# Graph layer on 8 cores: the row transfers of the first two far panels go to the head of the queue

**Profile.** How to read it: one execution, slowest core, us unless ns; L and a number is a source line. 1 busy time by engine, 2 the same in 40 slices (tenths; PEclk the granted TensorE clock), 3 DMA queues, 4 the chain that set the end, 5 groups by cost and what they waited for, 6 DMA issues and landing times.

```text
span 829.3 us, 3153 instructions; the slowest of 8 cores (825.8 to 829.3 us)
## 1 busy us (share of the span) xinstructions
PE 358.1 (43%) x612; PEld 155.0 (19%) x612; DVE 283.2 (34%) x195; ACT 256.2 (31%) x307; POOL 192.9 (23%) x136
## 2 busy tenths in 40 slices
PE   0205343354434352524325353536253433359875
PEld 0102111111111111202112111112121111124354
DVE  0244233333333333323333333333232333334354
ACT  0033232333333332323333333333232333353344
POOL 0894212121212112121212121221212121230001
PEclk9956658665677677775766677666776586869998
DMA  8999999999999999999999999999999999999992
GB/s 263 335 342 345 344 339 344 344 349 342 345 348 337 345 348 341 346 345 343 344 341 345 343 350 341 345 340 349 340 352 342 343 341 343 347 343 347 347 335 108
DMA packets 25940, 278.48 MB, mean 336 GB/s; under 512 B 2880, under 2 KB 3008, under 8 KB 11328
## 3 DMA queue, kind: packets, MB, share of 16 engines
q1 hardware_dynamic: 25488, 277.49, 97.4%
q10 hardware_dynamic: 432, 0.79, 0.4%
HBM read 277.22 MB, written 1.05 MB: 336 GB/s over the span
## 4 chain that ended last, share of the span: by engine, by line
DMA 87%; DVE 8%; SPq 3%; PE 1%; issue 1%; POOLq 0%; ACT 0%; POOL 0%; DVEq 0%; ACTq 0%
DMA row_ring<-rows 87%; DVE sums L350 7%; SPq L206 2%; PE ps L470 1%; SPq L219 1%; POOLq L90 0%; POOL rstd L280 0%; SPq L211 0%; DVEq L349 0%; ACT res L329 0%; SPq L218 0%; DVE stats L386 0%; ACT tail_y L304 0%; ACT row_ring L294 0%; DVE mean_var L388 0%
## 5 line engine op out<-in xcount | busy, mean ns | idle before, releaser
L423 PE MATMUL ps<-col_ring 128*128 128x512 f32 x424 | 300.9, 876 | 429.3 <-ACT col_ring L304 429.3
L350 DVE TENSOR_REDUCE sums<-row_ring 128x1 f32<-128x2048 f32 (+2 forms) x115 | 256.5, 2230 | 498.3 <-DMA row_ring<-rows 498.1
L294 ACT ACTIVATE row_ring<-row_ring 128x2048 f32<-128x2048 f32 (+2 forms) x115 | 214.5, 1865 | 512.4 <-DMA row_ring<-rows 512.2
L245 POOL TENSOR_TENSOR col_sum<-col_sum,col_ring 128x1024 f32<-128x1024 f32 x56 | 131.0, 2339 | 521.6 <-DMA col_ring<-far_colx 462.9
L423 PEld LDWEIGHTS ps<-col_ring 128*128 128x128 f32 x424 | 117.8, 292 | 611.3 <-issue 611.3
L249 POOL TENSOR_TENSOR dis<-deg,minus_half 128x1 f32<-128x1 f32 x56 | 32.8, 586 | 82.6 <-DVE deg L356 82.6
L304 ACT ACTIVATE col_ring<-col_ring,dis 128x256 f32<-128x256 f32 x53 | 26.1, 492 | 5.2 <-POOL dis L249 5.2
L423 PE MATMUL ps<-own 128*128 128x512 f32 x64 | 27.6, 592 | 0.0
L294 ACT ACTIVATION_READ_ACCUMULATOR row_ring<-row_ring 128x1 f32 x115 | 21.4, 186 | 0.0
L433 PE MATMUL ps<-wt_sb,xt_sb 128*128 128x256 f32 x12 | 5.3, 636 | 31.2 <-DVE wt_sb L341 31.2
L294 ACT ACT_TABLE_LOAD x1 | 1.3, 1283 | 46.8 <-DMA row_ring<-rows 46.8
(11 more groups left out here) (37 smaller groups left out, 47.8 us busy)
## 6 DMA issues: line engine op xcount, KB each, us to landing
row_ring<-rows SPq DMA_DIRECT2D x111, 2048.0 KB, 25.8
col_ring<-far_colx SPq DMA_DIRECT2D x53, 640.0 KB, 27.7
own<-own_colx SPq DMA_DIRECT2D x2, 2560.0 KB, 17.5
col_ring<-far_colx SPq DMA_DIRECT2D x3, 512.0 KB, 27.2
row_ring<-rows SPq DMA_DIRECT2D x1, 1024.0 KB, 18.0
out<-res SPq DMA_DIRECT2D x4, 256.0 KB, 2.4
row_ring<-rows SPq DMA_DIRECT2D x1, 512.0 KB, 13.0
row_ring<-rows SPq DMA_DIRECT2D x2, 256.0 KB, 5.0
```

What stands on the lines that cost most here:

```text
L245: pool.tensor_tensor(col_sum[:, :], col_sum[:, :], col(j), ALU.add).then_inc(col_sum_done, 1)
L294: act.activation(part, part, ACT.Copy, accum_out=sums[:, j, 1 + 2 * c:2 + 2 * c])\
L350: dve.tensor_reduce(sums[:, j, 2 + 2 * c:3 + 2 * c], row_ring[:, n % SLOTS, width // 2:width], AX_X, ALU.add).then_inc(dve_summed, 1)
L423: ins = pe.matmul(h_ps(h, i), x[:, h * P:(h + 1) * P], columns[:, i * BANK:(i + 1) * BANK], start=first, stop=last)
```

**Old kernel.**

| | us |
|---|---|
| measured, median of 3 (829.0 to 830.2) | 830.15 |
| profiled execution | 830.89 |
| its span, slowest core | 829.3 |
| spans of the eight cores | 825.8 to 829.3 |
| busy PE, DVE, ACT, POOL | 358.1, 283.2, 256.2, 192.9 |
| DMA traffic of the core | 278.48 MB, mean 336 GB/s |

**Reference program.**

```python
def gnn(x, adj, W, b):                      # x (8192, 256), adj (8192, 8192), float32
    deg = adj.sum(axis=1)
    dis = (deg + 1e-8) ** (-0.5)
    a_norm = dis[:, None] * adj * dis[None, :]
    return (a_norm @ x) @ W.T + b

def reference(x, adj, W, b):
    y = x + gnn(x, adj, W, b)
    return (y - mean(y)) / sqrt(var(y) + 1e-5)   # over the last axis
```

**Change tried.** SyncE issues the row chunks of panels 0 and 1 (chunks 0 to 3, which fill the row ring) before the own columns and the first eight far columns. The issue order of all that follows stays: columns 8 and 9, then rows 2, columns 10, and so on.

```diff
+FIRST_ROWS = SLOTS // CHUNKS
...
+            def load_rows(j):
+                for n, half, columns in chunks_of(j):
+                    if n >= SLOTS:
+                        sp.wait_ge(act_summed, n - SLOTS + 1)
+                        sp.wait_ge(dve_summed, n - SLOTS + 1)
+                    first = half * CHUNK + columns.start
+                    width = columns.stop - columns.start
+                    sp.dma_start(row_ring[:, n % SLOTS, 0:width], rows[j, :, first:first + width])\
+                        .then_inc(rows_in[n % SLOTS], 16)
+
+            for j in range(FIRST_ROWS):
+                load_rows(j)
             for i in range(OWN_LOADS):
                 per = OWN // OWN_LOADS
                 sp.dma_start(own[:, i * per:(i + 1) * per, :], own_colx[i, :, :, :]).then_inc(own_in[i], 16)
             for j in range(LEAD):
                 load_col(j)
             for j in range(FAR):
-                for n, half, columns in chunks_of(j):
-                    if n >= SLOTS:
-                        sp.wait_ge(act_summed, n - SLOTS + 1)
-                        sp.wait_ge(dve_summed, n - SLOTS + 1)
-                    sp.dma_start(row_ring[:, n % SLOTS, 0:columns.stop - columns.start], rows[j, :, half * CHUNK + columns.start:half * CHUNK + columns.stop])\
-                        .then_inc(rows_in[n % SLOTS], 16)
+                if j >= FIRST_ROWS:
+                    load_rows(j)
                 if j + LEAD < FAR:
                     load_col(j + LEAD)
```

**Forecast.** The prediction took the kernel to be bound by DMA traffic: 830.15 us plus some 11 us of idle DMA (about 87 to 98 us), less a little for rounding, gave 840.5 us, range 835.5 to 844.

**Outcome.** The kernel now needs 1.6% more time.

| | us |
|---|---|
| before, median of 5 (829.0 to 830.65) | 830.15 |
| after, median of 5 (842.69 to 847.38) | 843.49 |
| ratio | 1.0164, 95% interval 1.0152 to 1.0176 |
| profiled execution after, and its span | 847.38, 845.8 |
| spans of its eight cores | 835.2 to 845.8 |

The kernel is slower by 13.3 us. The profiled execution is the slowest of the five: its span is 16.5 us longer than that of the execution profiled before (845.8 against 829.3).

The account below looks back on a forecast made before the run.

Parts of the forecast that it names:

- its sum: Whole kernel: 830.15 us plus 11 us of idle DMA, less a little for rounding in landing times, giving 840.5 us.
- DMA sets the time, and time lost on it isn't made up: DMA queue: engines move 335 to 350 GB/s in nearly every slice, so DMA can't catch up after idling.
- When the own columns land, and the power after them: GpSimd's start: own columns land at about 49 us instead of 23.24, first power starts at 93 instead of 67.35.
- VectorE's wait is not what stops the ring: Row ring: VectorE waits for GpSimd's residual (about 71 us), yet frees slot 2 for chunk 6 at about 77, in time.
- When the queue empties and fills again: DMA queue before chunk 7: 27.9 MB queued end at 86.6 us, data flow again at about 98, some 11 us idle.
- the 2 us that was allowed: Chunk 7's restart: ScalarE has summed chunk 3 at 96 us, chunk 7's data flow at about 98.
- the row ring refills quickly: Row ring after the gap: refill is quick, as one chunk's sum takes 2.3 us and its transfer 6.
- the 11 us of the sum: DMA queue: idle from about 87 to 98 us, some 11 us added to the 830.15.
- some 0.65 us off for rounding: Whole kernel: a little taken off 830.15 + 11 for rounding in the landing times, to reach 840.5 us.
- The slow start: First slice of the kernel: DMA moves only 263 GB/s; long row packets might lift it.
- the way to a faster kernel: DMA queue and start: own columns land before 38, queue never empties, slow start lifts, 828 us; faster had chance 0.04.

Follow-up runs that it names:

- the second measurement of the change: The changed kernel, unedited, run again beside the kernel before on one chip: 843.8 us against 830.97, ratio 1.0151 (1.0127 to 1.0174).

**Why the prediction was right, and what its sum left out.**

**The main cause.** The change made the kernel 13.3 us slower (830.15 to 843.49) because the DMA queue ran dry for some 10 us, from about 86.5 to 96.5 us, and then refilled slowly. With the rows of two panels in front, the own columns reach GpSimd at 48.91 us instead of 23.24. GpSimd spends 44 us on own and far column sums before it computes the first panel's degree to the power -1/2, "the first power" from here on (at 92.69 instead of 67.35). ScalarE waits in program order for that power before it sums row chunk 3, the last of the four chunks that fill the ring, and only that sum frees the slot into which SyncE can issue chunk 7. The numbers that show it: with the changed order of transfers kept and only the first two powers moved forward on GpSimd, the kernel was level with the one before on the same chip (ratio 1.0020, interval 0.9998 to 1.0042, where the change has 1.0164). And in the old order of transfers, 25.24 us of extra GpSimd adds ahead of the own-column sums cost 9.5 us and brought the same gap.

**DMA sets the time, and time lost on it isn't made up.** Right. The kernel after moves the same 278.48 MB, at 341 to 345 GB/s from 120 to 800 us on its eight cores (344 on each before). Fifteen extra adds on GpSimd, which is busy for only 23% of the span, cost 23.6 us, and from 140 to 800 us that kernel moved 343 to 346 GB/s, no faster than the one before.

**When the own columns land, and the power after them.** Right. Forecast: 49 and 93 us. Measured: 48.91 and 92.69. The delay was 25.7 us for 8.4 MB put in front, and GpSimd's chain kept its length: 44.1 us before, 43.8 after. Its residual add of 128x2048 took 4.49 us. The Trainium skill, page "GPSIMD Engine Reference", section "3.1 Elementwise — side-by-side cycle accounting", gives 4497 ns for a float32 add of 2,048 elements; the trace agrees, with 4492 ns in the profile of the kernel before.

**VectorE's wait is not what stops the ring.** Right. VectorE waits for GpSimd's residual too, and the slot for chunk 6 was forecast to be free at about 77 us; chunk 6 was issued at 77.65, while the queue still held data. The run with the powers forward kept that wait (until 72.14) and its engines stayed full. It is not harmless in general: with fifteen extra adds in the old order the wait lasted until 82.52, and the queue was empty from about 82 to 90 us ahead of chunk 6 as well.

**When the queue empties and fills again.** Right for the first point: forecast 86.6, measured about 86.5. The restart was forecast at 98 and came at about 96.5, since chunk 7's data flowed sooner behind its issue than the 2 us that was allowed. So the gap was some 10 us where the sum had 11, but the traffic missing from 80 to 100 us is worth 10.9 us, as the first microseconds behind the restart were slow. Once the queued bytes had run out, almost nothing reached the DMA engines until chunk 7 was issued, while SyncE waited for the sum of chunk 3. The Trainium skill, page "DMA: Bandwidth & Descriptors", section "🔬 Anatomy of one DMA — SWDGE (gpsimd) path", says that a semaphore wait happens on the sequencer that issues, and that the DMA engines never wait on one; the trace agrees, with the pair of row issues stretched over 18.60 us and 0 GB/s in its last part.

**The terms that were missing.** The forecast was 840.5 us and the time 843.49, 3 us more. The step that was mis-sized is the ring's refill, taken to be free: "the row ring refills quickly". After the restart the DMA engines of the slowest core were busy 0.99 of the time, yet moved 300 GB/s from 100 to 120 us where the kernel before moved 345, which is 2.6 us. Over all eight cores it was 315 against 342, 1.6 us, and 315 again in the profiled execution of the second measurement of the change. A second term is that the metric is the slowest core, and that the cores lie further apart after the change. Where the change and the kernel before were measured again on one chip, the slowest core went from 829.5 to 842.0 us (means of 7 and 4 executions) and the median core from 828.1 to 839.2: 12.5 and 11.1 us. So on the median core the loss is the 11 us of the sum, and the slowest core adds 1.4. What spreads the cores isn't shown. The forecast also took some 0.65 us off for rounding, for which nothing stood. The slow start, which the way to a faster kernel named in the prediction wanted lifted, stayed: the eight cores moved 322 GB/s in the mean over the first 80 us before and after.

**A cost with a threshold.** Two panels ahead cost 13.3 us, one panel nothing that can be measured (ratio 1.0007, interval 0.9991 to 1.0022, on another chip). In the old order a GpSimd delay of 12.82 us cost nothing, one of 25.24 us cost 9.5, and one of 37.64 us cost 23.6. The queued bytes cover the first part of the delay, and past that each us costs about one. That the last two were measured on different chips, and that the longest delay stops VectorE too, leaves the slope rough.

**What to carry to other kernels.**

In a kernel bound by its transfers, write down what frees each ring slot, in program order through every engine, and compare its time with the time at which the bytes already queued run out. Putting transfers forward delays whatever feeds that chain; it is free until the queue is empty and costs about one us for one us from there. An engine that is busy for less than a quarter of the span, as GpSimd is here, can be the one that sets this. Then moving one or two small instructions forward can take back all that the order of the transfers cost, within the 0.4% that the runs resolve; no run shows it making the kernel faster than before.

**What the runs showed of the hardware that was not expected.**

After the dry stretch the DMA engines were busy but slower for about 20 us: 300 GB/s at a share of 0.99 on the slowest core after the change, against 345 before, and 298 to 331 on the eight cores, against 336 to 345. After ten extra adds it was 319, on a chip where kernels without the gap move 335 to 338 there. The launch shows the like: the kernel before moved 308 GB/s from 10 to 20 us at a share of 1.00. In both places all eight cores start to transfer at nearly the same time (their first powers lie between 91.60 and 93.15 us after the change); whether that is the reason wasn't tried.

The same kernel before took 830.15 and 830.97 us on two occasions and 844.3 us on another chip, where the four kernels that were profiled moved 337 to 340 GB/s from 120 to 800 us, against 344 for the kernel before on the first chip. For a kernel bound by transfers, times of different chips can't be compared without the kernel before beside them.
